# A selective-scan kernel on one core: the preparation of each tile pair packed into eight units, the B diagonals rebuilt in eight pieces, and a clamp moved off VectorE

## Chip, core and metric

The kernel runs on one core of a Trainium2 chip. The metric is the device time of one execution in microseconds. Engines are named PE (TensorE; PEld are its weight loads), DVE (VectorE), ACT (ScalarE), POOL (GpSimd) and SP (SyncE, which here only issues transfers).

## What is computed

For 64 sequences of 128 tokens, a low-rank embedding `h`, a selective scan over the layer-normed `h`, and an fp8-rounded matmul over the layer-normed sum:

```
h  = lora_down[x] @ lora_up                          # rank 16, width 1024
u  = layernorm(h)
xp = u @ x_proj_w.T;  dt_in, B, C = split(xp, 32, 16, 16)
dt = softplus(dt_in @ dt_proj_w.T + dt_proj_b)       # [b, l, 1024]
s_t = exp(dt_t * A) * s_{t-1} + dt_t * B_t * u_t     # 16 states per channel
y_t = sum_n s_t[n] * C_t[n] + D * u_t
h  = h + y
h  = h + fp8_matmul(layernorm(h), W) + bias
```

## The kernel before

Three stages follow each other: `setup_stage` (weights), `scan_stage` (nearly all of the time) and `ffn_stage` (the last matmul). The change touches the second only.

**Tiling.** The scan stage works in 16 groups of 4 sequences (512 tokens). A group has 64 **units**: 8 channel tiles of 128 channels (`k`), times 4 quads of states (`n`), times 2 pairs of sequences (`pr`), in this order. Two units are a **granule**; 16 units are one **pair** of channel tiles. In every unit `u`:

- PE (`trans`, L581) makes the scan's input `slot[u % 2]` from `u_tok` and `diag`, a tile of diagonal matrices that holds B. It waits until scan `u-2` has freed the slot.
- DVE (`scan`, L751) runs the recurrence into `s_hs[u % 8]`, with the decays `da` that ACT made (`exp_a`, L494, one granule at a time, up to four ahead).
- POOL (`cmul`, L413) multiplies a finished granule by C, in place.
- PE (`reduce_n`, L610) sums unit `u-6` over its states into `yp`, right behind `trans(u)`. At the first unit of a channel tile `residual` (L594, L596) opens `yp` ahead of it. ACT empties `yp` (`y_out`, L506).

**The preparation of a pair** goes through one PSUM tile, `pp`, so its steps cannot overlap each other: `z_job` on PE (L618), `softplus` on ACT (L449, L451, L453), `dt_max` on DVE (L760, makes `dtt`), `x_job` on PE (L625), `u_mul` on DVE (L771, makes `ux`), `u_job` on PE (L632), `u_out` on ACT (L460, makes `u_tok`). The fourth preparation of a group is that of the next group's first pair. Between them `pp` also serves the next group's embedding: POOL splits the gathered rows (`split_job` behind granule `POOL_SPLIT = 4`, last step L376), PE transposes them (`er_job`, L640), ACT copies them to `et_next` (L470), PE multiplies by the Gram matrix (`g_job`, L646), DVE forms the variance (`variance`, L781, L784, L786), POOL takes its power -0.5 and scales (`rstd_job`, from L388), PE transposes the scaled rows, and `c_out` and `b_job` give C and B. At the end DVE rebuilds `diag` from B (`diagonal`, L794).

**What sets the order.** Each engine runs one written order; tables of unit or granule numbers say behind which `trans`/`reduce_n`, scan, `exp_a` or `cmul` a step stands (`PE_Z`, `PE_X`, `PE_U`, `PE_E`, `PE_G`, `PE_R`, `PE_C`, `PE_B` in units of PE; `DVE_*` in units of DVE; `ACT_*` and `POOL_*` in granules). Across engines only semaphores order the work. DVE also has `h2_far` (L803) behind units 9 to 12, a maximum over what ACT's `h2_sums` (L516, L519; behind granules 5 to 8) has left in `junk`. Groups 1 to 14 are one hardware loop on each engine; groups 0 and 15 are written out.

Of the kernel before, what the change touches and what calls it, by code (L numbers as in the profile page):

```python
# [264 lines left out]
def scan_stage(nc, d, s):  # L265

    with ExitStack() as ctx:
# [299 lines left out]
        def _(pe):  # L567
            def trans(g, u):

                k, n, pr = u // K_UNITS, (u // 2) % NQ, u % 2  # L570
                if u < 2:
                    pe.wait_ge(diag_ready, g * 2 + (u + 1))
                if u % PAIR_UNITS == 0:
# [224 lines left out]

# [358 lines left out]
```

## Time and profile before

| | us |
|---|---|
| median of three runs | 3212.22 (3212.1 to 3213.33) |
| the profiled execution | 3213.63, of it span 3211.8 |
| DVE busy | 2866.3 (89% of the span) |
| PE busy | 2750.6 (86%) |
| POOL busy | 2623.4 (82%) |
| ACT busy | 1964.4 (61%) |
| scans | first at 87.6, last at 2855.6 |

No engine is busy all the time, and three of them are close together. So the shares decide little; the table to read is who sits idle before what, unit by unit, within one turn of the group loop. Times below are microseconds from the span's start.

### The profile page before, as it was taken

What the parts mean: (1) busy time and instruction counts of PE and PEld (TensorE: products, weight loads), DVE (VectorE), ACT (ScalarE), POOL (GpSimd) and SP (SyncE); (2) the same over time, 40 slices, a digit from 0 to 9 for tenths busy, and PEclk for the clock granted to TensorE, in tenths of its full rate; (3) what the DMA queues carried; (4) which work ended last, traced back from release to release, by engine and by line L of the source; (5) the groups of instructions that cost most, each with busy time, mean ns of one, the idle gap of its engine ahead of it and who ended that gap; (6) DMA issues with size and microseconds to landing.
All of it is one profiled execution on the core that took longest, in us unless ns stands there. A gap on an engine that the chain in (4) does not pass through costs nothing. (4 is left out here: it accounts for less than half of the span.)

```text
span 3211.8 us, 53893 instructions
## 1 busy us (share of the span) xinstructions
PE 2750.6 (86%) x20242; PEld 1916.0 (60%) x20242; DVE 2866.3 (89%) x1710; ACT 1964.4 (61%) x2894; POOL 2623.4 (82%) x906
## 2 busy tenths in 40 slices
PE   2788888898989888888889898988888888958999
PEld 1566666666656666666666665666666666643443
DVE  6989899998989898989999898989898999967776
ACT  3567566665657566666666575756666666634443
POOL 2889889797979888898979797988889897954444
PEclk9999999999999999999999999999999999989999
DMA  4002020201010010202020101001020202015664
GB/s 127 1 1 80 1 80 1 80 1 72 9 54 27 18 64 1 80 1 80 1 80 1 69 13 53 28 16 65 1 80 1 80 1 79 1 66 184 220 221 174
DMA packets 43516, 177.93 MB, mean 55 GB/s; under 512 B 7273, under 2 KB 9073, under 8 KB 35122
## 3 DMA queue, kind: packets, MB, share of 16 engines
q1 hardware_dynamic: 29714, 136.36, 11.5%
q10 hardware_dynamic: 11552, 37.85, 3.6%
q0 software_dynamic: 2048, 0.53, 0.6%
q8 instruction: 187, 3.06, 0.4%
q14 instruction: 15, 0.12, 0.0%
HBM read 106.01 MB, written 67.63 MB: 54 GB/s over the span
## 5 line engine op out<-in xcount | busy, mean ns | idle before, releaser
L413 POOL TENSOR_TENSOR s_hs<-s_hs,cbc 128x2048 f32<-128x2048 f32 x512 | 2314.8, 4548 | 324.6 <-DVE s_hs L751 316.5
L751 DVE TENSOR_TENSOR_SCAN s_hs<-da,slot 128x1024 f32<-128x1024 f32 x1024 | 2268.3, 2268 | 151.1 <-PE slot L581 131.8
L494 ACT ACTIVATE da<-dtt,s_aneg 128x508 f32<-128x508 f32 x2048 | 1300.7, 707 | 815.3 <-DVE s_hs L751 792.2
L581 PE MATMUL slot<-diag,u_tok 64*128 64x256 f32 x8192 | 1207.9, 415 | 320.9 <-DVE s_hs L751 204.6
L610 PE MATMUL yp<-s_ident,s_hs 128*128 128x128 f32 x8192 | 1141.9, 284 | 14.1 <-POOL s_hs L413 14.1
L610 PEld LDWEIGHTS yp<-s_ident,s_hs 128*128 128x128 f32 x8192 | 903.4, 144 | 323.8 <-issue 290.5
L581 PEld LDWEIGHTS slot<-diag,u_tok 64*128 64x128 f32 x8192 | 731.3, 193 | 602.6 <-DVE s_hs L751 318.0
L919 POOL TENSOR_TENSOR w<-v,m 128x1024 f32<-128x1024 f32 x64 | 150.4, 2350 | 181.0 <-DVE m L1066 181.0
L994 PE MATMUL acc<-s_wq,qt 128*128 128x512 bf16 x1024 | 244.3, 382 | 0.0
L994 PEld LDWEIGHTS acc<-s_wq,qt 128*128 128x128 bf16 x1024 | 92.6, 98 | 106.4 <-issue 16.4
L1078 DVE SCALAR_TENSOR_TENSOR o<-acc,cm,h_in 128x1024 f32<-128x1024 f32 x64 | 82.2, 1284 | 75.7 <-PE acc L1000 75.7
L939 ACT ACTIVATE qt<-qp 128x1024 bf16<-128x1024 bf16 x64 | 65.5, 1023 | 137.2 <-PE qp L985 137.2
L760 DVE TENSOR_TENSOR dtt<-pp,ez 128x1024 f32<-128x1024 f32 x64 | 78.0, 1218 | 71.9 <-ACT ez L453 71.9
L460 ACT ACTIVATE u_tok<-pp 128x1024 f32<-128x1024 f32 x64 | 64.7, 1011 | 101.6 <-PE pp L632 101.6
L948 ACT ACTIVATE v<-h_in,nb,sc 128x1024 f32<-128x1024 f32 x64 | 79.3, 1241 | 37.2 <-issue 27.7
L506 ACT ACTIVATE h2o<-yp 128x512 f32<-128x512 f32 x128 | 74.9, 585 | 42.4 <-PE yp L610 42.3
L516 ACT ACTIVATE junk<-h2o 128x1024 f32<-128x1024 f32 x64 | 67.2, 1050 | 41.5 <-DVE s_far L803 39.7
L803 DVE TENSOR_REDUCE s_far<-junk 128x1024 f32 (+1 forms) x64 | 76.6, 1197 | 14.0 <-ACT junk L519 14.0
L771 DVE TENSOR_TENSOR ux<-pp,dtt 128x512 f32<-128x512 f32 x128 | 80.8, 673 | 0.0
L519 ACT ACTIVATE junk<-h2o,s_nmean 128x1024 f32<-128x1024 f32 x64 | 73.6, 1150 | 7.1
L1072 DVE TENSOR_TENSOR q<-w,m 128x1024 bf16<-128x1024 f32 x64 | 77.7, 1214 | 0.0
L451 ACT ACTIVATE ez<-ez,knee 128x1024 f32<-128x1024 f32 x64 | 73.6, 1151 | 2.1
(150 smaller groups left out, 1293.1 us busy)
## 6 DMA issues: line engine op xcount, KB each, us to landing
cbc<-c_scratch SPq DMA_DIRECT2D x64, 1024.0 KB, 4.7
h_scratch<-h2o SPq DMA_DIRECT2D x16, 2048.0 KB, 7.3
h_in<-h_scratch ACTq DMA_DIRECT2D x64, 512.0 KB, 4.5
out_h<-o SPq DMA_DIRECT2D x64, 512.0 KB, 4.3
s_hs<-in_ffn_wT ACTq DMA_DIRECT2D x8, 512.0 KB, 10.4
s_eraw<-in_lora_down,s_idcur POOLq DMA_INDIRECT x64, 4.5
s_wst<-part SPq DMA_DIRECT2D x6, 129.5 KB
c_scratch<-ct SPq DMA_DIRECT2D x16, 32.0 KB, 1.6
```

What stands on the lines that cost most here:

```text
L413: nc.gpsimd.tensor_tensor(h, h, cbc[:, 4 * n:4 * n + 4, :].rearrange("p n (b t) -> p b n t", b=GB), ALU.mult).then_inc(p_ready, 1)
L494: m = nc.scalar.activation(da[:, gi % NDA, :, i, 1:SEQ], dtt[:, (k // 2) % 2, k % 2, :].rearrange("p (b t) -> p b t", b=GB)[:, :, 1:SEQ], ...
L581: m = nc.tensor.matmul(to[:, :, half * HALF:(half + 1) * HALF], ut[rows, (k // 2) % 2, 2 * pr + half, (k % 2) * P:(k % 2 + 1) * P], diag[r ...
L610: m = nc.tensor.matmul(yp[:, k % 2, b * P:(b + 1) * P], hs[:, u % NHS, c:c + SEQ], ident[:, :], start=False, stop=u % K_UNITS == K_UNITS - ...
L751: nc.vector.tensor_tensor_scan(hs[:, u % NHS, :], da[:, (u // 2) % NDA, 2 * (u % 2):2 * (u % 2) + 2, :, :].rearrange("p b n t -> p (b n t) ...
L760: nc.vector.tensor_tensor(dtt[:, side, :, :], pp[:, :].rearrange("p (j t) -> p j t", j=2), ez[:, :, :], ALU.max).then_inc(dt_ready, 1)
L771: m = nc.vector.tensor_tensor(ux[:, :, :].rearrange("p j (r h b t) -> p (j r) h b t", r=2, h=2, b=2)[:, :, :, bp, :], pp[:, :].rearrange(t ...
L919: nc.gpsimd.tensor_tensor(w[:, j % 2, :], v[:, j % 2, :], m[:, j % 2, :], ALU.add).then_inc(w_ready, 1)
L948: nc.scalar.activation(v[:, j % 2, :], h2[:, j, :], ACT.Identity, bias=nb[:, bass.ds(i * UN + j, 1)], scale=sc[:, bass.ds(i * UN + j, 1)]) ...
L994: nc.tensor.matmul(acc[:, j % 2, n * HD:(n + 1) * HD], qt[:, j % 2, k, :], wq[:, k, n * HD:(n + 1) * HD], start=k == 0, stop=False)
L1072: nc.vector.tensor_tensor(q[:, j % 2, :], w[:, j % 2, :], m[:, j % 2, :], ALU.subtract).then_inc(q_ready, 1)
L1078: nc.vector.scalar_tensor_tensor(o[:, j % OP, :], acc[:, j % 2, :], cm[:, 3:4], h2[:, j, :], ALU.mult, ALU.add).then_inc(o_ready, 1)
```

## The change

Five things are edited, all in `scan_stage`.

1. The tables of step positions. A pair's `z`, `max`, `x`, `ux`, `u` now stand behind units B, B+2, B+4, B+4, B+6, with B = 2, 16, 30, 44. `er_job` moves from unit 13 to 11, `g_job` from 16 to 13, the second `er_job` from 31 to 25, `c_out` from 34 to 27, `b_job` from 62 to 53. POOL's `split_job` stays behind granule 4; `rstd_job` moves from granule 9 to 8.
2. The first `z_job` of a group reads `et_next` in place of its copy `et`, and no longer waits for the copy.
3. `diagonal` works in eight pieces of 128x512, one behind each of the scans 56 to 63 (one behind the other ahead of group 0), in place of two of 128x2048 behind scans 62 and 63. `trans(u)` of the next group waits for piece `u` alone.
4. The clamp of the variance leaves DVE: ACT takes the Relu of `vsum` (`variance_out`, behind granule 9), POOL adds eps as the first of its small steps.
5. PE's second `z_job` waits for `vsum_ok` where it waited for `var_ready`.

```
-PE_Z = {2: 1, 19: 2, 38: 3, 50: 4}
-PE_U = {11: 1, 28: 2, 47: 3, 59: 4}
-PE_E, PE_G, PE_R, PE_C, PE_B = 13, 16, 31, 34, 62
-ACT_SP = {4: 1, 13: 2, 23: 3, 29: 4}
-ACT_ET, ACT_E, ACT_R, ACT_C = 2, 10, 19, 20
-DVE_MAX = {5: 1, 22: 2, 41: 3, 53: 4}
-POOL_SPLIT, POOL_RSTD = 4, 9
+PE_Z = {2: 1, 16: 2, 30: 3, 44: 4}
+PE_U = {8: 1, 22: 2, 36: 3, 50: 4}
+PE_E, PE_G, PE_R, PE_C, PE_B = 11, 13, 25, 27, 53
+ACT_SP = {2: 1, 9: 2, 16: 3, 23: 4}
+ACT_ET, ACT_E, ACT_VAR, ACT_R, ACT_C = 3, 7, 9, 14, 15
+DVE_MAX = {4: 1, 18: 2, 32: 3, 46: 4}
+POOL_SPLIT, POOL_RSTD = 4, 8
...
+                nc.gpsimd.tensor_tensor(var[:, 0, :], var[:, 1, :], eps[:, :], ALU.add).then_inc(pool_chain, 1)
+                pool.wait_ge(pool_chain, at + 1)
...
+            def variance_out(ahead):
+
+                act.wait_ge(vsum_ok, ahead + 1)
+                nc.scalar.activation(var[:, 1, :], vsum[:, :], ACT.Relu).then_inc(var_ready, 1)
...
-                        pe.wait_ge(et_ok, g + 1)
-                        pe.wait_ge(diag_ready, g * 2 + 2)
-                        z_job(g * PAIRS + 1, 1, et)
+                        pe.wait_ge(diag_ready, g * K_UNITS + K_UNITS)
+                        z_job(g * PAIRS + 1, 1, etn)
...
-                dve.wait_ge(vsum_ok, ahead + 1)
-                nc.vector.tensor_scalar(var[:, 0, :], vsum[:, :], 0.0, EPS, ALU.max, ALU.add).then_inc(var_ready, 1)
-
-            def diagonal(g, ahead, pr):
-
+
+            def diagonal(g, ahead, i):
+
+                n, pr = i // 2, i % 2
                 dve.wait_ge(b_full, ahead + 1)
                 if not static(g, -1):
-                    dve.wait_ge(v_full, g * UNITS + (UNITS - 1 + pr))
-                c = 2 * pr * STATE
+                    dve.wait_ge(v_full, g * UNITS + (UNITS - K_UNITS + i + 1))
                 nc.vector.tensor_tensor(
-                    diag[:, 2 * pr:2 * pr + 2, :, :].rearrange("p r n t -> p (r n) t"),
-                    pp[:, c:c + 2 * STATE].unsqueeze(2).to_broadcast([P, 2 * STATE, HALF]),
-                    id2[:, :].unsqueeze(1).to_broadcast([P, 2 * STATE, HALF]), ALU.mult).then_inc(diag_ready, 1)
+                    diag[:, 2 * pr:2 * pr + 2, 4 * n:4 * n + 4, :],
+                    pp[:, 0:4 * STATE].rearrange("p (r n) -> p r n", r=4)[:, 2 * pr:2 * pr + 2, 4 * n:4 * n + 4]
+                    .unsqueeze(3).to_broadcast([P, 2, 4, HALF]),
+                    id2[:, :].unsqueeze(1).unsqueeze(1).to_broadcast([P, 2, 4, HALF]), ALU.mult).then_inc(diag_ready, 1)
```

On PE, in group 0, units 10 to 13 before: a `trans` (L581, 4 matmuls), a `reduce_n` (L610, 8 transposes), and what stands behind them.

```order
L581 MATMUL slot<-diag,u_tok 128x4x64 x4
L610 MATMUL yp<-s_ident,s_hs 128x128 x8
L581 MATMUL slot<-diag,u_tok 128x4x64 x4
L610 MATMUL yp<-s_ident,s_hs 128x128 x8
L632 MATMUL pp<-s_ident,ux 128x128 x8
L581 MATMUL slot<-diag,u_tok 128x4x64 x4
L610 MATMUL yp<-s_ident,s_hs 128x128 x8
L581 MATMUL slot<-diag,u_tok 128x4x64 x4
L610 MATMUL yp<-s_ident,s_hs 128x128 x8
L640 MATMUL pp<-identb,est 96x128 x4
```

The same stretch of PE after the change, units 8 to 13 (L593, L622, L644, L652 and L658 are the `trans`, `reduce_n`, `u_job`, `er_job` and `g_job` of the new file).

```order
L593 MATMUL slot<-diag,u_tok 128x4x64 x4
L622 MATMUL yp<-s_ident,s_hs 128x128 x8
L644 MATMUL pp<-s_ident,ux 128x128 x8
L593 MATMUL slot<-diag,u_tok 128x4x64 x4
L622 MATMUL yp<-s_ident,s_hs 128x128 x8
L593 MATMUL slot<-diag,u_tok 128x4x64 x4
L622 MATMUL yp<-s_ident,s_hs 128x128 x8
L593 MATMUL slot<-diag,u_tok 128x4x64 x4
L622 MATMUL yp<-s_ident,s_hs 128x128 x8
L652 MATMUL pp<-identb,est 96x128 x4
L593 MATMUL slot<-diag,u_tok 128x4x64 x4
L622 MATMUL yp<-s_ident,s_hs 128x128 x8
```

`u_job` stood behind unit 11 and stands behind unit 8; the transposes of the split rows (L640, now L652) stood behind unit 13 and stand behind unit 11, so two more `trans` of the same group are queued behind their wait.

On DVE, the end of a turn of the loop, before (the last scans and the branch back):

```order
L751 SCALAR_TENSOR_TENSOR s_hs<-da,slot 128x1024
L794 TENSOR_TENSOR diag<-pp,id 128x2048
L748 REGISTER_ALU
L751 SCALAR_TENSOR_TENSOR s_hs<-da,slot 128x1024
L794 TENSOR_TENSOR diag<-pp,id 128x2048
L317 REGISTER_ALU
L317 COMPARE_AND_BRANCH
```

And after (the last three of eight such scans):

```order
L762 SCALAR_TENSOR_TENSOR s_hs<-da,slot 128x1024
L803 TENSOR_TENSOR diag<-pp,id 128x2x256
L758 REGISTER_ALU
L759 REGISTER_ALU
L762 SCALAR_TENSOR_TENSOR s_hs<-da,slot 128x1024
L803 TENSOR_TENSOR diag<-pp,id 128x2x256
L759 REGISTER_ALU
L762 SCALAR_TENSOR_TENSOR s_hs<-da,slot 128x1024
L803 TENSOR_TENSOR diag<-pp,id 128x2x256
L318 REGISTER_ALU
L318 COMPARE_AND_BRANCH
```

Six quarter-size pieces now stand ahead of scan 62, and two behind scans 62 and 63.

## Rows read from the trace of the kernel before

**Rows 1.** One turn of the loop: us; PE, PEld, DVE, ACT, POOL busy; clock; DMA.

```profile
1123.67:1297.67 174.00, 151.48 (x1161) 110.82 (x1157) 160.32 (x86) 112.83 (x173) 154.03 (x53) 0.97 0.10 38
```

**Rows 2.** Waits within that turn: us in total, times, longest.

```profile
DVE s_hs L751 <- PE slot L581: 9.1, 5, 5.3
```

**Rows 3.** DVE in order of time: start, us, engine, line, xcount, [idle before].

```profile
1237.96 1.23 DVE L760 TENSOR_TENSOR dtt<-pp,ez 128x1024 f32<-128x1024 f32 x1 [1.63 <-ACT ez L453]
...
1258.73 2.29 DVE L751 TENSOR_TENSOR_SCAN s_hs<-da,slot 128x1024 f32<-128x1024 f32 x1 [5.26 <-PE slot L581]
1261.92 11.25 DVE L751 TENSOR_TENSOR_SCAN s_hs<-da,slot 128x1024 f32<-128x1024 f32 x5 [0.91 <-PE slot L581]
1275.72 1.23 DVE L760 TENSOR_TENSOR dtt<-pp,ez 128x1024 f32<-128x1024 f32 x1 [2.54 <-ACT ez L453]
```

**Rows 4.** PE's `trans` of unit 48, behind the `u_job` of unit 47.

```profile
1257.08 1.61 PE L581 MATMUL slot<-diag,u_tok 64*128 64x256 f32 x8 [4.88 <-ACT u_tok L460]
```

**Rows 5.** PE's `z_job`, and ACT's first of three steps of `softplus`.

```profile
1137.92 0.60 PE L618 MATMUL pp<-et,s_wst 99*128 99x512 bf16 x2
...
1139.88 1.09 ACT L449 ACTIVATE ez<-pp,knee 128x1024 f32<-128x1024 f32 x1
```

**Rows 6.** The clamp: ns min/median/max over the program.

```profile
L786 DVE TENSOR_SCALAR var<-vsum x16: 171/1125/2456, 42.1 to 2572.4; 128x4 f32<-128x4 f32 x16
```

**Rows 7.** The same of the multiplies nearest to a piece.

```profile
L771 DVE TENSOR_TENSOR ux<-pp,dtt x128: 661/679/683, 66.6 to 2808.9; 128x512 f32<-128x512 f32 x128
...
L794 DVE TENSOR_TENSOR diag<-pp,id x32: 2264/2265/2282, 71.7 to 2694.7; 128x2048 f32<-128x2048 f32 x32
```

**Rows 8.** PE, then DVE, where the loop branches back.

```profile
1122.78 1.13 PE L581 MATMUL slot<-diag,u_tok 64*128 64x256 f32 x8
1123.84 1.09 PE L610 MATMUL yp<-s_ident,s_hs 128*128 128x128 f32 x8
1129.11 2.08 PE L581 MATMUL slot<-diag,u_tok 64*128 64x256 f32 x8 [4.17 <-DVE s_hs L751]
...
1119.31 4.44 DVE L751 TENSOR_TENSOR_SCAN s_hs<-da,slot 128x1024 f32<-128x1024 f32 x2
1123.67 2.26 DVE L794 TENSOR_TENSOR diag<-pp,id 128x2048 f32<-128x2048 f32 x1
...
1131.32 2.29 DVE L751 TENSOR_TENSOR_SCAN s_hs<-da,slot 128x1024 f32<-128x1024 f32 x1 [1.00 <-PE slot L581]
```

**Rows 9.** PE at the end of group 14, where the loop ends and nothing branches.

```profile
2692.66 1.13 PE L581 MATMUL slot<-diag,u_tok 64*128 64x256 f32 x8 [1.06 <-DVE diag L794]
```

**Rows 10.** POOL, last step of `split_job`.

```profile
1166.82 0.31 POOL L376 TENSOR_TENSOR est<-erest,est 128x64 bf16<-128x64 f32 x1
```

**Rows 11.** PE, units 11 and 13.

```profile
1158.52 1.09 PE L610 MATMUL yp<-s_ident,s_hs 128*128 128x128 f32 x8
...
1167.17 0.42 PE L640 MATMUL pp<-identb,est 128*96 128x128 bf16 x4 [0.95 <-POOL est L376]
```

**Rows 12.** DVE, scan 12 and the maxima around it.

```profile
1165.04 2.28 DVE L751 TENSOR_TENSOR_SCAN s_hs<-da,slot 128x1024 f32<-128x1024 f32 x1
1167.23 1.20 DVE L803 TENSOR_REDUCE s_far<-junk 128x1024 f32 x1
```

**Rows 13.** ACT, `h2_sums` of the last sequence, `exp_a` and the copy to `et_next`.

```profile
1163.49 1.04 ACT L516 ACTIVATE junk<-h2o 128x1024 f32<-128x1024 f32 x1
...
1165.80 0.19 ACT L519 ACTIVATION_READ_ACCUMULATOR junk<-h2o,s_nmean  x1
...
1170.65 2.55 ACT L494 ACTIVATE da<-dtt,s_aneg 128x508 f32<-128x508 f32 x4 [0.84 <-DVE s_hs L751]
1173.11 0.57 ACT L470 ACTIVATE et_next<-pp 96x512 bf16<-96x512 bf16 x1
```

**Rows 14.** DVE's waits in group 0 (first row) and in group 15.

```profile
DVE dtt L760 <- ACT ez L453: 4.4, 3, 2.5
...
DVE s_hs L751 <- issue: 6.3, 2, 5.7
```

More of the change, by code:

```diff
@@ L56 @@
 NDA, NHS = 4, 8
-CHAIN = 14
-PE_Z = {2: 1, 19: 2, 38: 3, 50: 4}
-PE_X = {7: 1, 24: 2, 43: 3, 55: 4}
-PE_U = {11: 1, 28: 2, 47: 3, 59: 4}
-PE_E, PE_G, PE_R, PE_C, PE_B = 13, 16, 31, 34, 62
-ACT_SP = {4: 1, 13: 2, 23: 3, 29: 4}
-ACT_UT = {8: 1, 17: 2, 27: 3, 31: 4}
-ACT_ET, ACT_E, ACT_R, ACT_C = 2, 10, 19, 20
+CHAIN = 15
+PE_Z = {2: 1, 16: 2, 30: 3, 44: 4}
+PE_X = {6: 1, 20: 2, 34: 3, 48: 4}
+PE_U = {8: 1, 22: 2, 36: 3, 50: 4}
+PE_E, PE_G, PE_R, PE_C, PE_B = 11, 13, 25, 27, 53
+ACT_SP = {2: 1, 9: 2, 16: 3, 23: 4}
+ACT_UT = {6: 1, 13: 2, 20: 3, 27: 4}
+ACT_ET, ACT_E, ACT_VAR, ACT_R, ACT_C = 3, 7, 9, 14, 15
 ACT_Y = {1: 6, 5: 7, 9: 0, 13: 1, 17: 2, 21: 3, 25: 4, 29: 5}
 ACT_STATS = {5: 0, 6: 1, 7: 2, 8: 3}
-DVE_MAX = {5: 1, 22: 2, 41: 3, 53: 4}
-DVE_UX = {8: 1, 25: 2, 44: 3, 56: 4}
-DVE_VAR = 17
+DVE_MAX = {4: 1, 18: 2, 32: 3, 46: 4}
+DVE_UX = {6: 1, 20: 2, 34: 3, 48: 4}
+DVE_VAR = 13
 DVE_FAR = {9: 0, 10: 1, 11: 2, 12: 3}
 POOL_GATHER = {1: (0, 1), 2: (2, 3)}
-POOL_SPLIT, POOL_RSTD = 4, 9
+POOL_SPLIT, POOL_RSTD = 4, 8
 def static(g, value):
@@ L280, in scan_stage @@
         c15 = sb("c15", [P, GB], FP32)
+        eps = sb("eps", [P, GB], FP32)
         one = sb("one", [P, 1], FP32)
@@ L387, in rstd_job @@
                 pool.wait_ge(var_ready, ahead + 1)
+                nc.gpsimd.tensor_tensor(var[:, 0, :], var[:, 1, :], eps[:, :], ALU.add).then_inc(pool_chain, 1)
+                pool.wait_ge(pool_chain, at + 1)
                 nc.gpsimd.tensor_tensor(var[:, 1, :], var[:, 0, :], mhalf[:, :], ALU.pow).then_inc(pool_chain, 1)
-                pool.wait_ge(pool_chain, at + 1)
+                pool.wait_ge(pool_chain, at + 2)
                 nc.gpsimd.tensor_tensor(var[:, 2, :], var[:, 1, :], var[:, 1, :], ALU.mult).then_inc(pool_chain, 1)
-                pool.wait_ge(pool_chain, at + 2)
+                pool.wait_ge(pool_chain, at + 3)
                 nc.gpsimd.tensor_tensor(var[:, 3, :], var[:, 2, :], var[:, 0, :], ALU.mult).then_inc(pool_chain, 1)
-                pool.wait_ge(pool_chain, at + 3)
+                pool.wait_ge(pool_chain, at + 4)
                 nc.gpsimd.tensor_tensor(var[:, 2, :], var[:, 3, :], mhalf[:, :], ALU.mult).then_inc(pool_chain, 1)
-                pool.wait_ge(pool_chain, at + 4)
+                pool.wait_ge(pool_chain, at + 5)
                 nc.gpsimd.tensor_tensor(var[:, 3, :], var[:, 2, :], c15[:, :], ALU.add).then_inc(pool_chain, 1)
-                pool.wait_ge(pool_chain, at + 5)
+                pool.wait_ge(pool_chain, at + 6)
                 nc.gpsimd.tensor_tensor(var[:, 4, :], var[:, 3, :], var[:, 1, :], ALU.mult).then_inc(pool_chain, 1)
-                pool.wait_ge(pool_chain, at + 6)
+                pool.wait_ge(pool_chain, at + 7)
                 nc.gpsimd.tensor_tensor(esc[:, :, :], eraw[:, :, :], var[:, 4, :].unsqueeze(2).to_broadcast([P, GB, RANK]),
                                         ALU.mult).then_inc(pool_chain, 1)
-                pool.wait_ge(pool_chain, at + 7)
+                pool.wait_ge(pool_chain, at + 8)
                 pool.wait_ge(r_full, ahead)
-                split(esc[:, :, :], 1, ahead, 11)
+                split(esc[:, :, :], 1, ahead, 12)
             def cmul(g, gi):
@@ L433, in _ @@
             nc.gpsimd.memset(one[:, :], 1.0)
+            nc.gpsimd.memset(eps[:, :], EPS)
             nc.gpsimd.memset(knee[:, :], KNEE)
@@ L535, in body @@
                         h2_sums(g - 1, ACT_STATS[gi])
+                    if gi == ACT_VAR and not last:
+                        variance_out(g + 1)
                     if gi in ACT_SP and not (last and ACT_SP[gi] == PAIRS):
@@ L552, in _ @@
             et_out(0, 0)
+            variance_out(0)
             act.wait_ge(const_ok, 1)
@@ L570, in trans @@
                 k, n, pr = u // K_UNITS, (u // 2) % NQ, u % 2
-                if u < 2:
-                    pe.wait_ge(diag_ready, g * 2 + (u + 1))
+                if u < K_UNITS:
+                    pe.wait_ge(diag_ready, g * K_UNITS + (u + 1))
                 if u % PAIR_UNITS == 0:
@@ L680, in body @@
                         else:
-                            pe.wait_ge(var_ready, g + 2)
+                            pe.wait_ge(vsum_ok, g + 2)
                         z_job(g * PAIRS + 2, 2, et)
@@ L713, in _ @@
             g_job(0)
-            pe.wait_ge(var_ready, 1)
+            pe.wait_ge(vsum_ok, 1)
             er_job(0, 1)
@@ L817, in body @@
                         variance(g + 1)
-                    if u >= UNITS - 2:
-                        diagonal(g, g + 1, u - (UNITS - 2))
+                    if u >= UNITS - K_UNITS:
+                        diagonal(g, g + 1, u - (UNITS - K_UNITS))
             nc.vector.tensor_copy(identb[:, :], ident[:, :]).then_inc(id_ok, 1)
@@ L832, in _ @@
             round_weight(4)
-            diagonal(-1, 0, 0)
-            diagonal(-1, 0, 1)
+            for i in range(K_UNITS):
+                diagonal(-1, 0, i)
             for k in range(5, KT):
```

## Prediction, made before the changed kernel was run

> **What bounds the kernel now.** I read the busy time of one turn of the group loop first. A turn takes 174.00 us; DVE is busy 160.32 of it, POOL 154.03, PE 151.48 [rows 1]. No engine is full, so the turn is DVE's work plus its idle time, and the question is which waits end the idle time. The table of waits and DVE's own timeline give them: 9.1 us are scans that wait for PE's `slot` [rows 2], the rest are two waits of `dt_max` for `softplus`. In order of time, a turn has 1.00 us ahead of its first scan [rows 8], 1.63 before the third `dt_max`, 5.26 and 0.91 at unit 48, and 2.54 before the fourth `dt_max` [rows 3]; what the 9.1 leave, 1.9, is mostly the second scan's wait of 1.5, just after the first. The wait at unit 48 has a plain cause: the third pair's `u_job` stands behind unit 47, and `trans(48)` needs the `u_tok` that ACT copies from it, so PE sat 4.88 us [rows 4].
>
> **What the change takes away.** Scans back to back start every 2.18 us (two run from 1119.31 to 1123.67, where the diagonal starts, and are drawn 0.08 us longer than that [rows 8]); call the end of scan n E(n).
>
> - *The wait at unit 48.* `u_job` goes to unit 36, twelve units ahead of its use. 5.26 + 0.91 = 6.17 us go.
> - *The two `dt_max` waits.* Before, ACT reached the fourth `softplus` only behind `exp_a(29)`, which waits for scan 51, while `dt_max` stood behind scan 53: two scans of slack for 2.5 us of `exp_a` [rows 13] and 3.4 of `softplus` (three steps like the first, 1.1 [rows 5]). Now `exp_a` of granules 9, 16 and 23 is released by scans 11, 25 and 39 and is done before `z_job` (units 16, 30, 44). What decides is `z_job`: PE starts `trans(B)` at E(B-2) and needs 1.1 for it and 1.0 for `reduce_n` [rows 8] (some 0.5 more with a `residual`) and 0.6 for `z` [rows 5]; with 3.4 of `softplus` that is at most 6.6 us, against four scans, 8.7. 1.63 + 2.54 = 4.17 us go. By the same count `ux` (B+4) and `u_job` (B+6) have over 2 us to spare, and `da` is ready 3 us early.
> - *The clamp.* It costs 1125 ns for 4 elements, but 171 ns where POOL was not multiplying [rows 6]. Less 0.08 of overlap it gives 1.04 us of DVE back. The Relu on ACT and one more small POOL step lie on engines that are idle for 61 and 20 us per turn [rows 1]: nothing. If POOL were the bound, its step would cost 0.3.
>
> Together 11.38 us per turn.
>
> **What the change adds.**
>
> - *Pieces.* The nearest row is the 128x512 multiply that also reads PSUM: 679 ns [rows 7], of which 0.09 overlap with the next instruction, so 0.59. Eight are 4.68; the two whole ones were 2 x 2.19 = 4.37 [rows 7, 8]. Added 0.31; with no overlap, 1.0. The Trainium skill (VectorE: DVE Perf Modes) gives (N+151)/0.96 ns for an fp32 `tensor_tensor`, 691 ns at 512, by which the sum would be the upper of the two; the row is close to it, and what the overlap leaves only the timeline shows.
> - *The branch back.* PE's last `reduce_n` of a turn ends at 1124.93 and `trans(0)` starts 4.18 us later, at 1129.11, though the first diagonal was done at 1125.93; it then takes 2.08 us in place of 1.13 [rows 8]. At the end of group 14, where nothing branches, `trans` starts 0.1 us after the diagonal [rows 9]. So PE's way back costs about 4.2 us, whatever DVE does. Before, two whole diagonals on DVE hid most of it. Now six of eight pieces stand earlier, and from E(61) DVE has two scans and three pieces, 6.1 us, while PE needs 0.1 + 2.15 (trans and reduce 63) + 4.18 + 2.21 = 8.6. DVE waits 2.5 us where it waited 1.00 [rows 8]. Added 1.5, in 13 turns. Bounds: 0 if PE's way back shortens, 2.8 if `trans(63)` starts as late after E(61) as before (1.3 us). The Trainium skill (Runtime: NRT & Kernel Launch, Instruction fetch mechanics) says that a taken branch out of the fetched window forces a fetch before execution goes on; that speaks against every edit that takes DVE work away from this place, and the gap in the trace agrees with it.
> - *The early transposes.* This is the largest. POOL's `split_job` stays behind granule 4, and POOL multiplies without a pause from scan 1 up to it; it ends at 1167.13 [rows 10], PE starts the transposes at 1167.17 and had already waited 0.95 for it, at unit 13 [rows 11]. Now they stand behind unit 11, where PE is done at 1159.6 [rows 11], and nothing makes POOL earlier. PE sits 7.6 us, with `trans(12)` and `trans(13)` queued behind. After a gap of 4.2 us a `trans` took 2.08 [rows 8], so I take PE at its half clock: transposes 0.75, `trans(12)` 2.1, and scan 12 starts near 1170.1 in place of 1165.04 [rows 12]. Then ACT is late too: its copy to `et_next` now stands at granule 7, ahead of `exp_a(8)` and of the `h2_sums` that the fourth `h2_far` needs. Released at 1167.95, the copy (0.57), `exp_a` (2.5) and the sums (1163.49 to 1165.99, 2.5) end at 1173.5 [rows 13]. That `h2_far` stood at 1167.23 [rows 12], so DVE is 6.3 us late. Bounds: 3.7 with PE at full clock and the sums hidden; 7.8 if scan 13 waits as long as the second scan of a turn does now (1.5).
>
> **The sum.** A turn with branch: -11.38 + 0.31 + 1.5 + 6.3 = -3.3 us, 13 times, 42.5. Group 14 has no branch: 4.8. Group 0: its `dt_max` waits are 4.4 [rows 14], at unit 48 it loses 6.1, its clamp is the 2.46 one [rows 6]; against that the early transposes cost more, 7.1, since it has no `h2_far` ahead of them; 5.5 net. Group 15 prepares nothing: it loses its wait at unit 48 (5.7 [rows 14] and 1.0) and one `dt_max` wait of 1.5: 8.2. Together 61 us. The profiled execution took 3213.6, so 3152.6; against the median of the runs, 3212.2, it is **3151 us**, 1.9% less. The first and last part of the program are untouched.
>
> **Rivals.**
>
> - *A: no new wait at the transposes.* If POOL reaches the split before PE asks, or DVE never feels it, 14 x 6.3 + 7.1 = 95 us more are gained: **3056 us**. For it: no engine but DVE needs `trans(12)` at once. Against it: PE already waited 0.95 at unit 13, in the trace, and two units are 6.6 us of DVE there. Chance 0.08.
> - *B: the removed waits come back as POOL's lag.* `rstd_job` (4.8 us, and 0.3 longer) now stands behind granule 8, in a stretch of 12 scans with no other DVE step between them; a granule takes POOL 4.5 us against 4.36 for two scans, so the lag stays and `reduce_n` of units 24 to 30 waits for it. At 0.8 us each, four times, that is 3.2 us in 15 groups: **3199 us**. For it: POOL is busy 154 of 174 us [rows 1]. Against: the late transposes leave POOL idle just before. Chance 0.09.
> - *C: the pieces are held up by POOL as the clamp was.* Each of eight would cost 0.95 us more (1125 less 171 ns [rows 6]), 7.6 per group, 15 times: 3151 + 114 = **3265 us**, slower. It decides from 0.51 us per piece, a piece of 1.1 us. Against it: both multiplies that read PSUM, of 512 and of 2048 elements, vary by 20 ns over 160 instructions beside POOL's work [rows 7]. Chance 0.06. The Trainium skill (SBUF — State Buffer, SBUF: two separate sides) has the rule for both: the port pair shared with GpSimd is an exclusive lock, taken by a VectorE instruction in a two-port mode or with two SBUF inputs. By it the clamp waits and a piece, with one input in PSUM, does not; the rows agree.
>
> **How the numbers follow.** The forecast has 0.70; A, B and C 0.23; 0.07 is for what I haven't seen, split over both sides. Its own range comes from the bounds: transposes 3.7 to 7.8 per group (-37, +22), branch 0 to 2.8 (-20, +17), pieces up to +10, a part of the removed waits left over (+30). Not all at one end at once: **3108 to 3192**; A and C stay outside, B just. Faster by over 0.2% (6 us, about what a measurement of this kernel tells from no change): forecast, A, B, 0.85. Within 0.2%: 0.06. Slower: 0.09.
>
> **What would show it.** Right: no DVE wait at unit 48 and none before `dt_max`; PE's `er_job` idle 7 to 8 us per turn behind POOL's `est`, a wait of about 5 us before scan 12 and of about 1 before the fourth `h2_far`; pieces of 0.66 to 0.69 us; 2.5 us before scan 0 after the branch; a turn of 170.7 us. Wrong: a turn of 164 (A), `reduce_n` waiting for POOL by 3 us per turn (B), pieces over 1 us (C), or a wait at a place that this count has with slack to spare.

## The result, and the profile of the changed kernel

| kernel | median us (lowest to highest) | runs |
|---|---|---|
| before | 3212.77 (3212.1 to 3214.39) | 4 |
| changed | 3114.22 (3110.85 to 3115.57) | 4 |

The ratio is 0.9691 [0.9674, 0.9708]: 98.5 us or 3.1% faster. The forecast was 3151 us: the side is right, and the time lies inside the range of 3108 to 3192, but only 6 us from its lower end: 37 us of gain were not counted.

The page of the changed kernel: span, and busy time, share and instructions of each engine.

```profile
span 3113.8 us, 54106 instructions
...
PE 2737.4 (88%) x20242; PEld 1912.5 (61%) x20242; DVE 2845.9 (91%) x1790; ACT 1952.8 (63%) x2910; POOL 2620.1 (84%) x923
```

One turn of the group loop, counted from one group's first piece of the diagonal to the next group's, as [rows 1] count it from first diagonal to first diagonal (stretch, length, busy time of PE, PEld, DVE, ACT, POOL, granted clock), and DVE's and PE's waits in it (total us, times, longest). It answers [rows 1, 2].

```profile
1070.84:1238.93 168.09, 150.72 (x1159) 110.61 (x1158) 159.12 (x92) 112.16 (x174) 153.86 (x54) 0.97 0.11 39
```

```profile
PE pp L652 <- POOL est L377: 7.5, 1, 7.5
DVE s_hs L762 <- PE slot L593: 7.5, 3, 4.5
...
PE slot L593 <- DVE diag L803: 4.2, 1, 4.2
...
DVE s_far L813 <- ACT junk L528: 1.3, 1, 1.3
```

The four DVE waits are these, at the turn's start and behind unit 11, in DVE's timeline (start, length, operation, idle time before it and what ended it). It answers [rows 3, 8, 12].

```profile
1087.49 0.66 DVE L803 TENSOR_TENSOR diag<-pp,id 128x512 f32<-128x512 f32 x1
1088.08 2.27 DVE L762 TENSOR_TENSOR_SCAN s_hs<-da,slot 128x1024 f32<-128x1024 f32 x1
1090.27 0.66 DVE L803 TENSOR_TENSOR diag<-pp,id 128x512 f32<-128x512 f32 x1
1092.93 2.29 DVE L762 TENSOR_TENSOR_SCAN s_hs<-da,slot 128x1024 f32<-128x1024 f32 x1 [2.00 <-PE slot L593]
1096.13 9.07 DVE L762 TENSOR_TENSOR_SCAN s_hs<-da,slot 128x1024 f32<-128x1024 f32 x4 [0.91 <-PE slot L593]
...
1130.84 2.29 DVE L762 TENSOR_TENSOR_SCAN s_hs<-da,slot 128x1024 f32<-128x1024 f32 x1 [4.55 <-PE slot L593]
...
1134.38 1.22 DVE L813 TENSOR_REDUCE s_far<-junk 128x1024 f32 x1 [1.25 <-ACT junk L528]
```

PE at the same two places, for [rows 8, 11].

```profile
1085.92 1.09 PE L622 MATMUL yp<-s_ident,s_hs 128*128 128x128 f32 x8
1091.19 1.62 PE L593 MATMUL slot<-diag,u_tok 64*128 64x256 f32 x8 [4.18 <-DVE diag L803]
...
1119.53 1.09 PE L622 MATMUL yp<-s_ident,s_hs 128*128 128x128 f32 x8
1128.12 0.66 PE L652 MATMUL pp<-identb,est 128*96 128x128 bf16 x4 [7.49 <-POOL est L377]
1128.71 2.08 PE L593 MATMUL slot<-diag,u_tok 64*128 64x256 f32 x8
```

PE's two long waits are the ones that were foreseen: 7.49 us for POOL's split (7.6 forecast) and 4.18 us at the branch, though the last diagonal was done at 1090.93. DVE waits 4.55 and 1.25 us behind the first, 2.00 and 0.91 behind the second. Nothing else is left: in all 14 groups of the loop, `dt_max` and unit 48 wait for nothing.

**Where the time went.** Groups 1 to 14 took 2437.2 us before and 2356.1 after. These rows give the busy time of the engines in that stretch and DVE's waits, before, then after.

```profile
259.69:2696.89 2437.20, 2126.35 (x16198) 1555.53 (x16198) 2244.46 (x1191) 1579.79 (x2409) 2156.56 (x729) 0.97 0.11 38
...
DVE s_hs L751 <- PE slot L581: 128.7, 74, 5.7
DVE dtt L760 <- ACT ez L453: 58.4, 28, 2.5
```

```profile
250.94:2607.02 2356.08, 2117.08 (x16202) 1553.95 (x16200) 2227.64 (x1262) 1570.14 (x2422) 2154.05 (x743) 0.96 0.11 39
...
DVE s_hs L762 <- PE slot L593: 108.3, 46, 5.0
DVE s_far L813 <- ACT junk L528: 17.5, 14, 1.3
```

The waits add up by place as follows (us in 14 groups; branch in 13).

| term | forecast | before | after | change |
|---|---|---|---|---|
| `dt_max` | -58.4 | 58.4 | 0 | -58.4 |
| unit 48, first wait | -73.6 | 77.2 | 0 | -77.2 |
| other short waits for `slot` (the second one at unit 48 among them) | -12.7 | 19.5 | 0 | -19.5 |
| early transposes: scan 12, `h2_far` | +88.2 | 0 | 81.1 | +81.1 |
| first scans after the branch | +19.5 | 32.0 | 44.7 | +12.8 |
| DVE busy (clamp -14.6, pieces +4.3) | -10.2 | 2244.5 | 2227.6 | -16.8 |
| gaps too short for the table of waits | 0 | 5.6 | 2.6 | -3.0 |
| sum | -47.2 | | | -81.0 |

Group 0 brought 8.8 us (5.5 forecast), group 15 up to its last scan 9.2 (8.2). Behind the last scan the changed kernel takes 1.1 us more (355.0 for 353.9), for which the forecast had nothing.

### The profile page after: what moved, and what is told of

Read it like the earlier page. It is cut to its first block and busy times, and to the rows that moved or that the text cites. A ratio compares the mean times of both kernels' runs of the same rounds, so it can differ in the third digit from the quotient of the medians.

```text
span 3113.8 us, 54106 instructions
## 1 busy us (share of the span) xinstructions
PE 2737.4 (88%) x20242; PEld 1912.5 (61%) x20242; DVE 2845.9 (91%) x1790; ACT 1952.8 (63%) x2910; POOL 2620.1 (84%) x923
## 5 line engine op out<-in xcount | busy, mean ns | idle before, releaser
L762 DVE TENSOR_TENSOR_SCAN s_hs<-da,slot 128x1024 f32<-128x1024 f32 x1024 | 2267.1, 2267 | 118.8 <-PE slot L593 109.1
L503 ACT ACTIVATE da<-dtt,s_aneg 128x508 f32<-128x508 f32 x2048 | 1286.8, 706 | 237.7 <-DVE s_hs L762 237.7
L593 PE MATMUL slot<-diag,u_tok 64*128 64x256 f32 x8192 | 1197.6, 412 | 164.8 <-DVE s_hs L762 109.2
L622 PE MATMUL yp<-s_ident,s_hs 128*128 128x128 f32 x8192 | 1136.5, 283 | 4.3 <-POOL s_hs L416 3.0
L622 PEld LDWEIGHTS yp<-s_ident,s_hs 128*128 128x128 f32 x8192 | 899.6, 143 | 312.5 <-issue 270.4
L593 PEld LDWEIGHTS slot<-diag,u_tok 64*128 64x128 f32 x8192 | 727.2, 191 | 445.0 <-DVE s_hs L762 285.9
L453 ACT ACTIVATE ez<-pp,knee 128x1024 f32<-128x1024 f32 x64 | 71.3, 1114 | 441.5 <-PE pp L630 441.5
L1004 PEld LDWEIGHTS acc<-s_wq,qt 128*128 128x128 bf16 x1024 | 92.6, 98 | 106.7 <-issue 16.8
L652 PE MATMUL pp<-identb,est 128*96 128x128 bf16 x128 | 17.0, 273 | 127.8 <-POOL est L377 127.8
L813 DVE TENSOR_REDUCE s_far<-junk 128x1024 f32 (+1 forms) x64 | 77.2, 1207 | 33.7 <-ACT junk L528 33.1
L474 ACT ACTIVATE et_next<-pp 96x512 bf16<-96x512 bf16 x32 | 18.9, 592 | 125.6 <-PE pp L652 125.6
L652 PEld LDWEIGHTS pp<-identb,est 128*96 128x96 bf16 x128 | 12.8, 158 | 131.4 <-POOL est L377 107.9
L803 DVE TENSOR_TENSOR diag<-pp,id 128x512 f32<-128x512 f32 x128 | 84.7, 666 | 0.0
```

Of the source, the lines that this page charges most:

```text
L503: m = nc.scalar.activation(da[:, gi % NDA, :, i, 1:SEQ], dtt[:, (k // 2) % 2, k % 2, :].rearrange("p (b t) -> p b t", b=GB)[:, :, 1:SEQ], ...
L593: m = nc.tensor.matmul(to[:, :, half * HALF:(half + 1) * HALF], ut[rows, (k // 2) % 2, 2 * pr + half, (k % 2) * P:(k % 2 + 1) * P], diag[r ...
L622: m = nc.tensor.matmul(yp[:, k % 2, b * P:(b + 1) * P], hs[:, u % NHS, c:c + SEQ], ident[:, :], start=False, stop=u % K_UNITS == K_UNITS - ...
L762: nc.vector.tensor_tensor_scan(hs[:, u % NHS, :], da[:, (u // 2) % NDA, 2 * (u % 2):2 * (u % 2) + 2, :, :].rearrange("p b n t -> p (b n t) ...
L803: nc.vector.tensor_tensor(diag[:, 2 * pr:2 * pr + 2, 4 * n:4 * n + 4, :], pp[:, 0:4 * STATE].rearrange("p (r n) -> p r n", r=4)[:, 2 * pr: ...
L813: nc.vector.tensor_reduce(s["far"][:, bass.ds(at, 1)], junk[:, b % 2, :], AX.X, ALU.max).then_inc(far_done, 1)
```

## The experiments

Each edit is made in the changed kernel, but for the last. Experiments 1 to 4, 5 to 8 and 9 to 12 ran on one chip each, beside the kernel before, whose median there was 3213.45, 3212.84 and 3212.43 us. The ratios are those to the kernel before, with a 95% interval.

**1. The transposes two units later.**

```
-PE_E, PE_G, PE_R, PE_C, PE_B = 11, 13, 25, 27, 53
+PE_E, PE_G, PE_R, PE_C, PE_B = 13, 15, 25, 27, 53
-ACT_ET, ACT_E, ACT_VAR, ACT_R, ACT_C = 3, 7, 9, 14, 15
+ACT_ET, ACT_E, ACT_VAR, ACT_R, ACT_C = 3, 8, 9, 14, 15
-DVE_VAR = 13
+DVE_VAR = 15
```

> The changed kernel with the first transposes of the split rows back behind unit 13, g_job behind 15, the variance behind scan 15, and ACT's copy to et_next behind granule 8 instead of 7. Theory 1 (the early transposes cost what the profile of the changed kernel shows, 4.55 us before scan 12 and 1.25 before the fourth maximum in each of 14 turns, about 6 in group 0): both waits go, 14 x 5.8 + 6 = 87 us, so about 3027 us, and PE waits about 1 us for POOL's est per turn. Theory 2 (POOL, busy 154 of 168 us, takes over as the bound when this wait goes, by making reduce_n wait): at most half of it comes back, 3070 us or more, with new waits of PE for POOL's s_hs.

Measured: 3051.33 us, 0.9492 [0.9476, 0.9508], 63 us less than the changed kernel. The wait of scan 12 is gone, but `h2_far` still waits, as DVE's timeline shows:

```profile
1101.28 2.28 DVE L762 TENSOR_TENSOR_SCAN s_hs<-da,slot 128x1024 f32<-128x1024 f32 x1
1104.98 1.22 DVE L813 TENSOR_REDUCE s_far<-junk 128x1024 f32 x1 [1.43 <-ACT junk L528]
```

PE's transposes now wait 0.85 us and hide it. ACT is what is late: it works without a pause from the first `softplus` on (with the copy of `et`, 1.04 us, the four sums, 2.5 us each, and `exp_a`), so the last sums end at 1104.86 whatever PE does. Of the 24 us missed against the lower figure 20 are this: 1.2 to 1.4 us in each of 14 groups.

**2. POOL's split one granule earlier**, the transposes left at unit 11.

```
-POOL_SPLIT, POOL_RSTD = 4, 8
+POOL_SPLIT, POOL_RSTD = 3, 8
```

> The changed kernel with POOL's split_job behind granule 3 instead of 4; PE's order stays. Theory 1: est is ready 4.5 us earlier, PE's wait for it falls from 7.5 to about 3 us, which PE's lead over DVE hides (scan 12 is not late), and the copy on ACT is early enough for the fourth maximum: 85 us less, about 3029 us. Theory 2 (POOL becomes the bound): 3070 us or more. If the half clock of PE is what makes scan 12 late and not the 7.5 us: also about 3029, so this run does not tell these two apart, but the granted clock after a gap of 3 us will be seen.

Measured: 3054.94 us, 0.9500 [0.9484, 0.9516]. PE's wait shrinks to 2.8 to 3.3 us in the loop, and scan 12 waits no more. But `h2_far` still waits 1.7 to 1.9 us for ACT in each of 14 groups, 26 us in all, which is the miss against the lower figure. Order of POOL or order of PE, the answer is nearly the same: the 60 us lay in the distance between `split_job` and `er_job`.

**3. Only ACT's copy behind the sums.**

```
-ACT_ET, ACT_E, ACT_VAR, ACT_R, ACT_C = 3, 7, 9, 14, 15
+ACT_ET, ACT_E, ACT_VAR, ACT_R, ACT_C = 3, 8, 9, 14, 15
```

> The changed kernel with only ACT's copy to et_next moved from granule 7 to 8, so behind the sums of the last sequence. Theory 1: the wait of the fourth maximum for ACT (1.25 us, 13 or 14 times) goes and the 4.55 us before scan 12 stay: 17 us less, 3097 us. Theory 2 (the maximum's wait only hides a wait for PE at scan 13, which comes in its place): 3110 to 3114 us, with a wait for slot before scan 13.

Measured: 3099.57 us, 0.9641 [0.9625, 0.9657]. That is 15 us less than the changed kernel, of the 17.5 that `h2_far` waited in the loop. The second half of the chain (PE late, then ACT's copy late, then the sums late) is as the prediction had it.

**4. Two groups per turn of the loop**, so that only every second boundary branches.

```
-            with engine.Fori(1, GROUPS - 1) as g:
-                body(g, False)
+            with engine.Fori(0, (GROUPS - 2) // 2) as h:
+                body(h * 2 + 1, False)
+                body(h * 2 + 2, False)
```

> The changed kernel with two groups written out per turn of the hardware loop, so PE branches back 6 times instead of 13. Theory 1 (PE's gap of 4.2 us is the branch): at the 7 boundaries without a branch the waits of 2.0 and 0.9 us before the first two scans go, 7 x 2.9 = 20 us less, 3094 us. Theory 2 (the gap belongs to the change of group, whatever the control flow): 3114 us and 13 gaps as before.

Measured: 3094.19 us, 0.9626 [0.9610, 0.9643]. Where no branch stands, PE goes on 0.53 us behind its predecessor with the pieces at hand, and DVE has no wait; at the 6 branches left, PE sits 4.0 to 4.5 us and DVE 2.3 to 2.8 before the first scan. PE at a boundary without a branch:

```profile
1084.13 1.13 PE L594 MATMUL slot<-diag,u_tok 64*128 64x256 f32 x8 [0.71 <-DVE s_hs L763]
1085.19 1.09 PE L623 MATMUL yp<-s_ident,s_hs 128*128 128x128 f32 x8
1086.81 1.13 PE L594 MATMUL slot<-diag,u_tok 64*128 64x256 f32 x8 [0.53 <-DVE s_hs L763]
```

Seven branches less gave 20 us, 2.9 each. So the gap belongs to the way back.

**5. The changed kernel again**, beside 6 and 7.

> The changed kernel as it is, beside its variants on one chip: 3114 us, the measure for the two differences under 1% below.

Measured: 3114.38 us, 0.9688 [0.9675, 0.9701].

**6. Two whole diagonals, all else as changed.** The body of `diagonal` and the waits of `trans` and `z_job` for it are again those of the kernel before; the call is this.

```
-                    if u >= UNITS - K_UNITS:
-                        diagonal(g, g + 1, u - (UNITS - K_UNITS))
+                    if u >= UNITS - 2:
+                        diagonal(g, g + 1, u - (UNITS - 2))
```

> The changed kernel with the diagonals made in two whole pieces behind scans 62 and 63 again; all tables stay. The count of the prediction (pieces cost 0.31 us per group and bare 1.5 us more of PE's way back per turn): 3114 - 15 x 0.3 - 13 x 1.5 = 3090 us. What the two profiles show (the first three waits of a turn 2.9 us with pieces, 2.7 with whole diagonals): 3114 - 4.6 - 2.2 = 3107 us. A rival: the pieces earn something that these rows do not show, and without them it is 3120 us or more.

Measured: 3073.01 us, 0.9560 [0.9547, 0.9573]: 41 us less, more than any figure ahead of the run. DVE and then PE at one turn's start:

```profile
1070.37 2.26 DVE L803 TENSOR_TENSOR diag<-pp,id 128x2048 f32<-128x2048 f32 x1
1072.55 2.27 DVE L762 TENSOR_TENSOR_SCAN s_hs<-da,slot 128x1024 f32<-128x1024 f32 x1
1074.74 2.26 DVE L803 TENSOR_TENSOR diag<-pp,id 128x2048 f32<-128x2048 f32 x1
1076.93 4.45 DVE L762 TENSOR_TENSOR_SCAN s_hs<-da,slot 128x1024 f32<-128x1024 f32 x2
```

```profile
1069.71 1.09 PE L622 MATMUL yp<-s_ident,s_hs 128*128 128x128 f32 x8
1073.56 2.08 PE L593 MATMUL slot<-diag,u_tok 64*128 64x256 f32 x8 [2.75 <-DVE diag L803]
```

The first scan of a turn waits for nothing, at all 13 branches. Three things come together, and no run tells their shares apart. `b_job` at unit 53 lets PE start `trans(63)` 0.8 us earlier than before, where `b_job` stood behind unit 62; two whole diagonals give PE 6.6 us from the start of the first to the end of the second; and PE's gap is 2.7 to 3.4 us here, 3.9 to 4.4 in the changed kernel. Over 13 turns the waits behind the branch are 9.0 us against 44.7, and with 0.31 in each of 15 groups for the pieces that is 40 of the 41 us.

**7. The clamp back on DVE, all else as changed** (ACT's Relu is left out, POOL's eps stays).

```
-                nc.scalar.activation(var[:, 1, :], vsum[:, :], ACT.Relu).then_inc(var_ready, 1)
...
+                dve.wait_ge(vsum_ok, ahead + 1)
+                nc.vector.tensor_scalar(var[:, 1, :], vsum[:, :], 0.0, None, ALU.max).then_inc(var_ready, 1)
```

> The changed kernel with the clamp on VectorE again (the maximum with 0; POOL's addition of eps stays), nothing on ACT. Theory 1: the instruction takes 1.1 us between POOL's multiplies and DVE is what the turn waits for, so 1.04 x 14 + 2.4 = 17 us more, 3131 us. Theory 2 (DVE had room there, since it waits for PE later in the turn anyway): 3114 us.

Measured: 3201.56 us, 0.9963 [0.9949, 0.9976]: 87 us more than the changed kernel, where 17 or nothing was expected. DVE's clamp (min/median/max ns), then its timeline, then POOL's and PE's beside it:

```profile
L789 DVE TENSOR_SCALAR var<-vsum x16: 170/4206/4214, 42.7 to 2564.8; 128x4 f32<-128x4 f32 x16
```

```profile
1172.01 4.21 DVE L789 TENSOR_SCALAR var<-vsum 128x4 f32<-128x4 f32 x1
1176.13 6.74 DVE L754 TENSOR_TENSOR_SCAN s_hs<-da,slot 128x1024 f32<-128x1024 f32 x3
1184.75 4.46 DVE L754 TENSOR_TENSOR_SCAN s_hs<-da,slot 128x1024 f32<-128x1024 f32 x2 [1.88 <-PE slot L585]
```

```profile
1171.69 4.51 POOL L416 TENSOR_TENSOR s_hs<-s_hs,cbc 128x2048 f32<-128x2048 f32 x1 [5.13 <-DVE s_hs L754]
```

```profile
1178.46 2.08 PE L585 MATMUL slot<-diag,u_tok 64*128 64x256 f32 x8 [4.64 <-DVE s_hs L754]
```

The clamp ends at 1176.22, POOL's multiply at 1176.20. It is held until that instruction is over. The wait at the transposes has stopped DVE and POOL both (POOL idled 5.13 us), and they start again in step: in all 15 groups that prepare a next one the clamp meets a multiply that is 0.32 or 0.33 us old. That the long wait is what sets this phase is read from the timelines; no run moved the one without the other. PE, idle meanwhile for 4.64 us, comes back at the lower of its two clocks (granted 0.50, so 1.2 GHz: 2.08 us for a `trans`, 1.13 at 2.4 GHz), and DVE waits 1.88 more. The clamp costs 15 x 4.1 = 62 us, the scans behind it wait 26 us in all (1.07 in group 0, then 1.5 to 1.9), and 7 of that come back at the branch, where DVE's waits are 37.6 us in place of 44.7. So 81 of the 87 us are seen.

**8. Room for ACT**: experiment 1 with the copy of `et` a granule earlier and the first `softplus` a granule later.

```
-ACT_SP = {2: 1, 9: 2, 16: 3, 23: 4}
+ACT_SP = {3: 1, 9: 2, 16: 3, 23: 4}
-ACT_ET, ACT_E, ACT_VAR, ACT_R, ACT_C = 3, 8, 9, 14, 15
+ACT_ET, ACT_E, ACT_VAR, ACT_R, ACT_C = 2, 8, 9, 14, 15
```

> The kernel with the later transposes (3051 us), and the first softplus of a group behind granule 3 instead of 2 and the copy to et behind granule 2 instead of 3, so that 3.5 us of ACT's work fall into the 13 us in which it waits for z_job. Theory 1 (the fourth maximum still waits 1.4 us because ACT runs without a pause from that softplus to the fourth sum): the wait goes in 14 turns, 20 us less, 3031 us. Theory 2 (POOL's lag is what holds the turn): 3051 us, the wait returns elsewhere, as PE waiting for POOL's s_hs.

Measured: 3035.2 us, 0.9443 [0.9429, 0.9458], 16 us less than experiment 1. `h2_far` waits no more in the loop. The miss of 4 us has a place: behind `rstd_job` PE now waits 0.5 to 1.0 us per turn for POOL's products, and the scan seven units later, behind `z_job`, waits 0.46 to 0.48.

**9. Experiments 6 and 8 together**, the same edits.

> The kernel with later transposes and room on ACT (3035 us), with the diagonals in two whole pieces as well. Theory 1 (each of the waits stands by itself, the whole diagonals hide PE's way back as they did alone, 41 us): 3035 - 41 = 2994 us. Theory 2 (POOL, busy 154 us per turn, becomes the bound once the turn falls to some 161 us): 3010 us or more, with PE's reduce_n waiting for POOL.

Measured: 2988.04 us, 0.9298 [0.9283, 0.9314], 6 us less than the sum of the two. DVE is busy 95% of the span, and of 109.1 us of waits for `slot` in the whole program 16.7 are left:

```profile
PE 2713.7 (91%) x20210; PEld 1894.7 (63%) x20242; DVE 2835.4 (95%) x1694; ACT 1956.5 (65%) x2910; POOL 2618.5 (88%) x923
```

```profile
DVE s_hs L762 <- PE slot L593: 16.7, 32, 1.9
DVE s_far L812 <- ACT junk L528: 16.6, 4, 13.3
```

Of these 16.7 us 7.0 stand at the 13 branches and 6.4 in one short wait per group, which follows PE's wait for POOL behind `rstd_job` (PE, then DVE):

```profile
1108.26 1.09 PE L622 MATMUL yp<-s_ident,s_hs 128*128 128x128 f32 x8 [0.92 <-POOL s_hs L416]
```

```profile
1124.45 4.46 DVE L762 TENSOR_TENSOR_SCAN s_hs<-da,slot 128x1024 f32<-128x1024 f32 x2 [0.46 <-PE slot L593]
```

**10. The same, seven groups per turn of the loop.**

```
+            with engine.Fori(0, 2) as h:
+                for j in range(7):
+                    body(h * 7 + (j + 1), False)
```

> The same with seven groups written out per turn of the loop, so that PE branches back once. Theory 1 (the whole diagonals leave 9 us of waits at 13 branches in all, as in the run with whole diagonals alone): 9 us less than the kernel without it, 2985 us. Theory 2 (the longer code costs at its fetch, on any engine): no gain, 2994 us or more.

Measured: 2987.3 us, 0.9296 [0.9281, 0.9312]: no gain that can be told. Without a branch PE waits for the whole diagonals instead, 2.06 and 2.04 us at most boundaries; the branch had been hidden there.

**11. 64 more transposes on PE, once, ahead of the loop**, which moves the loop's code.

```
+            for _ in range(64):
+                nc.tensor.transpose(pp[:, 0:P], ident[:, :], ident[:, :])
```

> The changed kernel with 64 more transposes on PE ahead of the group loop, where PE waits for POOL anyway (their result is overwritten), so that the loop's first instruction stands at another place of PE's code. Open is why PE's gap at the branch is 4.2 us in the kernel before, in the changed one and in most variants, but 2.9 us in the one with whole diagonals. Theory 1 (where the head of the loop lies in the code decides): the gap changes by over 0.5 us, and with it the time by 7 us or more either way. Theory 2 (what the other engines do at that moment decides): gap 4.2, 3114 us.

Measured: 3113.83 us, 0.9690 [0.9674, 0.9706]. PE's gap at the branch is 3.8 to 4.5 us as before. This shift of the code doesn't decide the gap.

**12. The kernel before, with the clamp alone moved** to ACT behind granule 11, and POOL adding eps (PE's second `z_job` waits for `vsum_ok`, as in the change).

```
-                nc.vector.tensor_scalar(var[:, 0, :], vsum[:, :], 0.0, EPS, ALU.max, ALU.add).then_inc(var_ready, 1)
...
+                nc.scalar.activation(var[:, 1, :], vsum[:, :], ACT.Relu).then_inc(var_ready, 1)
...
+                nc.gpsimd.tensor_tensor(var[:, 0, :], var[:, 1, :], eps[:, :], ALU.add).then_inc(pool_chain, 1)
```

> The kernel before with the clamp alone moved to ACT and POOL, all else as it was. Theory 1 (the clamp costs what its row shows in that kernel, 1.04 us in 14 turns and 2.4 in group 0): 17 us less, 3196 us. Theory 2 (its cost depends only on the instruction, and the 87 us that it cost in the new order are its price in any): 3125 us.

Measured: 3224.05 us (3216.25 to 3235.91, 9 runs), 1.0033 [1.0019, 1.0046]: 12 us slower (6 to 15 by the interval), where a gain was expected under both theories. DVE has its 1.0 us back and loses more. I read it so: while the clamp held DVE up for 1 us, POOL could catch up by as much. Now it falls behind by that and by its own eps step (0.28 us). POOL does not wait for ACT's Relu there (1182.89, ten us before POOL's step). So PE must wait for POOL behind `rstd_job`, 1.91 us where it was 0.75 in the kernel before. First that row of the kernel before, then PE and DVE of this run:

```profile
1199.22 1.09 PE L610 MATMUL yp<-s_ident,s_hs 128*128 128x128 f32 x8 [0.75 <-POOL s_hs L413]
```

```profile
1199.57 1.14 PE L593 MATMUL slot<-diag,u_tok 64*128 64x256 f32 x8
1202.62 1.68 PE L622 MATMUL yp<-s_ident,s_hs 128*128 128x128 f32 x8 [1.91 <-POOL s_hs L416]
1204.22 2.08 PE L593 MATMUL slot<-diag,u_tok 64*128 64x256 f32 x8
```

```profile
1206.35 4.46 DVE L763 TENSOR_TENSOR_SCAN s_hs<-da,slot 128x1024 f32<-128x1024 f32 x2 [1.29 <-PE slot L593]
1211.44 22.29 DVE L763 TENSOR_TENSOR_SCAN s_hs<-da,slot 128x1024 f32<-128x1024 f32 x10 [0.63 <-PE slot L593]
```

In the whole program PE waits 33.4 us for POOL's products (14.1 in the kernel before), DVE 160.4 for `slot` (131.8). This is the mechanism of rival B, in the old order. In the changed one PE waits 3.0 us for POOL, as the argument against the rival had it: the long wait at the transposes gives POOL time to catch up. But without that wait it is not much more, 13.2 us of PE and 6.4 of DVE in experiment 9.

## Why the prediction was right, and where it was short

**Removed waits: right.** Both `dt_max` waits went to the last tenth (58.4 us), and that of unit 48 too; it was 3.6 us larger over 14 groups than the 5.26 of the turn read. The slack that was counted unit by unit was there.

**The early transposes: right in mechanism, 0.5 us too high.** 4.55 + 1.25 in the turn shown, 5.8 per group over all, for 6.3 (7.1 us in 14 groups). Experiments 1, 2 and 3 show both halves of the chain. It was the largest loss within the change.

**The branch: right in mechanism, 0.5 us too high.** The forecast added 1.5 us per turn; the waits grew by 0.98 (44.7 less 32.0, in 13 turns). Over the 13 turns the first scan waits 2.20 us where 2.5 was forecast and 1.05 was before. PE's first `trans` behind the branch took 2.08 us in all 13 turns before, but 1.2 to 2.1 after, 1.62 in the turn shown, and the forecast had 2.08 in each. The waits behind the first one were left out of the sum; they shrink as well, from 1.4 to 1.24 us per turn.

**The short waits and DVE's pace: left standing in the sum.** I had read one turn's unit-48 stretch and took 0.91 from it. In all groups the kernel before has 19.5 us of short waits for `slot` besides the first one at unit 48 and those at the branch; all are gone, 6.8 more than counted. 5.2 of these 6.8 are one wait of 0.37 us per turn, ahead of scan 39, whose `trans` stands behind the `z_job` of unit 38. It is in the 9.1 of [rows 2], and the prediction put it at nothing when it called the remaining 1.9 "mostly" the second scan's 1.5. The rest, 9.6 us, is 6.6 in DVE's busy time, where every wait removed also gives back the 0.08 us by which neighbours overlap (102 waits before, 60 after, 3.4 us), and 3.0 in gaps too short to be listed. Of the 6.6, 3.2 stay unexplained. Groups 0 and 15 bring 4.3 more, and 1.1 are lost behind the last scan: 33.8 + 4.3 - 1.1 = 37.0, what is missing between 3152.6 and the profiled 3115.57 us. All these misses but the last lie on one side, so they add up, and none hides another. The range held because of its allowance for the transposes and the branch, from which 14 of the 37 us came; for waits that the one turn read did not show it had none.

**The pieces: right in size, wrong as a price.** They take 0.667 us each and POOL does not hold them (rival C):

```profile
L803 DVE TENSOR_TENSOR diag<-pp,id x128: 661/667/682, 71.3 to 2606.4; 128x512 f32<-128x512 f32 x128
```

But "0.31 + 1.5" compared them with whole diagonals in the old order, with `b_job` behind unit 62. Against whole diagonals in the new order they cost 41 us, 3.1 per turn (experiment 6). This part of the change is a loss.

**The clamp: right as a sum, wrong as a price.** Counted at 1.04 us per group, it is worth 87 us in the new order (experiment 7) and minus 12 alone in the old (experiment 12). Neither is in the forecast, and the forecast did not need them, as it went from one whole kernel to the other. But the claim that its POOL step costs "nothing" does not hold in every order: in experiment 12 the 0.28 us are part of a lag that PE waits for.

**The rivals.** A is out: the transposes' wait is there. B is out in the changed kernel: PE waits 3.0 us for POOL's products in the whole program, 14.1 before, and in the loop no wait of DVE for `slot` is left outside the two places. C is out. In the changed kernel's loop 126 us are the two waits left, of the transposes and of the branch; experiment 9, which takes nearly all of both away, runs in 2988 us, 4.1% below the changed kernel and 7.0% below the kernel before. It is the version to keep.

**Open.** Why PE's gap at the branch is 2.6 to 3.4 us with whole diagonals in the new order, and 3.8 to 4.6 otherwise. A shift of PE's code did not change it; nothing else was tried. Also open is why the nine runs of experiment 12 lie 20 us apart, and which part of the gain of experiment 6 each of its three causes has.

## What to carry to other kernels

When steps of a chain are moved, check each against its producer on the other engine as well as against its consumer: `er_job` moved two units ahead while `split_job` stayed, and that cost 60 us. Undo the parts one at a time in the new order: a part whose gain the sum puts at 1 us per group may be worth 6 (the clamp), and one that it charges with 2 may cost 3 (the pieces), since each hides or uncovers waits of the others. And when a wait is taken from the busiest engine, look at which other engine caught up during it: in experiment 12 POOL did, and the gain turned into a loss.

## What the runs showed of the hardware

A VectorE `tensor_scalar` of 4 elements per partition took 0.17 us alone, 1.12 in the kernel before and 4.21 in experiment 7. In both of the latter it ended within 0.05 us of the end of the GpSimd multiply that ran beside it; in the kernel before, that is the second of three (1171.78 + 2 x 4.51 = 1180.80, the clamp 1179.73 + 1.12 = 1180.85):

```profile
1179.73 1.12 DVE L786 TENSOR_SCALAR var<-vsum 128x4 f32<-128x4 f32 x1
```

```profile
1171.78 13.54 POOL L413 TENSOR_TENSOR s_hs<-s_hs,cbc 128x2048 f32<-128x2048 f32 x3
```

So in these runs its price is what is left of the other's instruction, and a change of phase made it four times dearer. The Trainium skill (SBUF — State Buffer, SBUF: two separate sides) states it: whichever of the two starts first keeps the shared pair for its whole instruction. The trace agrees, with 4.21 us where the multiply was 0.32 us old.

The two small operations of `variance` just ahead of the clamp, one of which reads PSUM, took 0.20 and 0.22 us beside the same multiply and were not held.

Where its loop branches back, PE sat idle for 3.8 to 4.6 us in most orders here, and for 2.6 to 3.4 with whole diagonals in the new order. DVE, whose loop branches too, showed no such gap: in experiment 6 its first scan follows the last diagonal at once. For ACT it can't be told, since it waits for others there. After such a gap PE's first `trans` took 2.08 us in some turns, 1.13 in others and values between, for the same gap (4.19 us with 2.08 and 4.18 with 1.18 in two turns of the changed kernel).
